# Flamingo block with attention and experts: stores awaited earlier, weight splits spread, and the softmax division on ScalarE

## What was changed

- In stage one the queue's engine waits for the stores of values, tokens and the first three octets of keys before it issues the last four key stores; those four now add to `kt_in`, and ScalarE's wait for a key load asks for 64 more.
- Piece 4 of the next group's weights is split at step 2 of octet 0 and piece 5 at step 3; before, both were split at step 3.
- The first keys are split ahead of the fourth copy of queries, not behind it.
- The probabilities are divided by ScalarE, in four copies with a scale for each partition, not by one multiply on VectorE.
- TensorE's wait for o_lo moves from the middle of the query projection to the end of it, or, in odd steps, to the second head of the output projection. The wait for `added` moves from inside `project_out` to the old place of that wait.

```diff
--- before.py
+++ after.py
@@ -110,7 +110,7 @@
     wq0 = [h.sb(f"wq_{part}0", [P, C, 256], F32R) for part in ("hi", "lo")]
     common.update(w_raw=w_raw, xt0=xt0, wq0=wq0, raw_in=[s.sem(f"raw_in{i}") for i in range(2)],
                   xt_in=[s.sem(f"xt_in{i}") for i in range(2)], w_hi_made=s.sem("w_hi_made"),
-                  w_lo_made=s.sem("w_lo_made"))
+                  w_lo_made=s.sem("w_lo_made"), kt_in=s.sem("kt_in"))
     wq_v = a["L0_xattn_Wq"].rearrange("(c p) (g n) -> g p c n", p=P, g=NKV)
 
     def first_piece(buf):
@@ -225,17 +225,19 @@
                                      ).then_inc(common["raw_in"][i], 16)
                     sp.wait_ge(x_stored[0], 64)
                     sp.dma_start(f32(xt0[:]), scratch["x"][0]).then_inc(common["xt_in"][0], 16)
+                if o == OCTETS - 1:
+                    for i in range(4):
+                        sp.wait_ge(k_stored[i], 16 * (OCTETS - 1))
+                        sp.wait_ge(v_stored[i], 16 * 4 * OCTETS)
+                    for i in range(2):
+                        sp.wait_ge(x_stored[i], 16 * 2 * OCTETS)
                 for g in range(NKV):
 
                     sp.wait_ge(k_copied, UNITS * o + 2 * g + 2)
                     sp.dma_start(scratch["k_full"][g, 2 * o:2 * o + 2].rearrange("q p n -> p q n"),
-                                 k_out[g][:].rearrange("p q b k -> p q (b k)")).then_inc(k_stored[g], 16)
-
-            for i in range(4):
-                sp.wait_ge(k_stored[i], 16 * OCTETS)
-                sp.wait_ge(v_stored[i], 16 * 4 * OCTETS)
-            for i in range(2):
-                sp.wait_ge(x_stored[i], 16 * 2 * OCTETS)
+                                 k_out[g][:].rearrange("p q b k -> p q (b k)")
+                                 ).then_inc(k_stored[g] if o < OCTETS - 1 else common["kt_in"], 16)
+
 
         @block.gpsimd
         def _(pool):
@@ -690,7 +692,7 @@
         ps_y = [b.ps("ps_y0", [P, 512]), ps_y1]
 
         raw_in, xt_in = common["raw_in"], common["xt_in"]
-        kt_in = keep.sem("kt_in")
+        kt_in = common["kt_in"]
         vt_in = keep.sem("vt_in")
         k_hi_made = keep.sem("k_hi_made")
         k_lo_made = keep.sem("k_lo_made")
@@ -739,8 +741,8 @@
                 return [4 + j] if t == 0 and j < 4 else []
             if isinstance(o, int) and o == 3 and 1 <= j <= 4:
                 return [j - 1]
-            if isinstance(o, int) and o == 0 and j in (3, 4):
-                return [4, 5] if j == 3 else [6, 7]
+            if o == 0 and j in (2, 3, 4):
+                return {2: [4], 3: [5], 4: [6, 7]}[j]
             return []
 
         stats, mean_var = common["stats3"], common["mean_var3"]
@@ -858,7 +860,7 @@
                                ACT.Copy).then_inc(q_hi_made, 1)
 
             def keys_hi(quad, quad_parity):
-                act.wait_ge(kt_in, 16 * (quad + 1))
+                act.wait_ge(kt_in, 16 * NKV + 16 * (quad + 1))
                 if not (isinstance(quad, int) and quad < 2):
 
                     act.wait_ge(scored, 4 * quad - 4)
@@ -901,6 +903,10 @@
                         last = act.activation(s_sb[:, i], s_sb[:, i], ACT.Exp, bias=nmax[:, i:i + 1],
                                               accum_out=sums[:, i:i + 1])
                     last.then_inc(exp_made, 1)
+                    act.wait_ge(p_made, 2 * m + 1)
+                    for i in range(4):
+                        last = act.activation(s_sb[:, i], s_sb[:, i], ACT.Copy, scale=rsums[:, i:i + 1])
+                    last.then_inc(p_made, 1)
                 if s.query:
                     if j % 4 == 1:
                         keys_hi(s.quad, (1 + j // 4) % 2)
@@ -916,8 +922,9 @@
             for i in range(4):
                 if i < 3:
                     split_piece(0, i + 1)
+                if i == 3:
+                    keys_hi(0, 0)
                 query_hi(0, 0, i)
-            keys_hi(0, 0)
             values_hi(0, 0)
             over_octets(act, lambda t, o, g: [step(Step(t, j), o, g) for j in range(8)])
             for j in range(4):
@@ -1001,9 +1008,6 @@
                 if s.scores:
                     dve.wait_ge(exp_made, m + 1)
                     dve.reciprocal(rsums[:], sums[:]).then_inc(p_made, 1)
-                    dve.wait_ge(p_made, 2 * m + 1)
-                    dve.tensor_tensor(s_sb[:], s_sb[:], rsums[:].unsqueeze(2).to_broadcast([P, 4, KEYS]),
-                                      ALU.mult).then_inc(p_made, 1)
                     dve.wait_ge(p_made, 2 * m + 2)
                     if s.at_least(1):
                         dve.wait_ge(p_stored, 16 * m)
@@ -1031,8 +1035,9 @@
             for i in range(4):
                 if i < 3:
                     split_piece(0, i + 1)
+                if i == 3:
+                    keys_low(0, 0)
                 query_lo(0, 0, i)
-            keys_low(0, 0)
             values_low(0, 0)
             over_octets(dve, lambda t, o, g: [step(Step(t, j), o, g) for j in range(8)])
             for j in range(4):
@@ -1102,9 +1107,9 @@
                 if o == 0 and s.j in (4, 5):
 
                     pe.wait_ge(w_lo_made, PIECES * g + 6 + 2 * s.half)
-                if s.half == 0 and s.at_least(8):
-                    pe.wait_ge(added, s.pair - 1)
                 for h in range(4 * s.half, 4 * s.half + 4):
+                    if h == 5:
+                        output_copied(s)
                     if h % 4 == 2 and s.m + 1 < STEPS:
 
                         pe.wait_ge(folded, s.m + 1)
@@ -1126,13 +1131,18 @@
                     project_queries(quad_parity, p, 0, range(C))
                     values_ready(s)
                     project_queries(quad_parity, p, 1, range(2))
-                    output_copied(s)
+                    if s.out and s.half == 0 and s.at_least(8):
+
+                        pe.wait_ge(added, s.pair - 1)
                     project_queries(quad_parity, p, 1, range(2, C))
                 for n in front.tiles_in(s):
                     front.turn(pe, n)
                 common["pe_extra"](pe, m)
                 if not s.query:
                     values_ready(s)
+                    if s.out and s.half == 0:
+                        pe.wait_ge(added, s.pair - 1)
+                if s.half == 0 or not s.out:
                     output_copied(s)
                 if s.out:
                     project_out(s, o, g)
```

## The computation

```python
def attention(latents, context):               # latents = layernorm(x): 32 batches x 64 tokens x 512
    hidden = concatenate([context, latents], axis=1)          # 128 keys in each batch
    q = (latents @ Wq).reshape(b, 64, 4, 8, 128)              # 4 key heads, 8 query heads for each
    k = (hidden @ Wk).reshape(b, 128, 4, 128)
    v = (hidden @ Wv).reshape(b, 128, 4, 128)
    scores = einsum('bqhgd,bkhd->bhgqk', q, k) / sqrt(128)
    out = einsum('bhgqk,bkhd->bqhgd', softmax(scores), v)
    return out.reshape(b, 64, 4096) @ Wo

x = x + tanh(g_xattn) * attention(layernorm(x), ctx)
x = x + tanh(g_ffn) * ffn(layernorm(x))        # 16 experts, 2 for each token, and a shared one
```

## Where the time went without the edit

| | |
|---|---|
| median of 3 runs | 1470.88 us (1469.86 to 1471.56) |
| profiled execution, its own time | 1476.83 us |
| its span | 1475.1 us |
| TensorE matmul (PE) busy | 1412.1 us, 96% |
| weight load (PEld) busy | 1250.5 us, 85% |
| VectorE (DVE) busy | 1041.4 us, 71% |
| ScalarE (ACT) busy | 787.5 us, 53% |
| GpSimd (POOL) busy | 193.3 us, 13% |

### Its profile

The page is one execution under the profiler, slowest core; times in us unless marked ns, Lnnn a source line. Parts: engine busy times, 40 slices in busy tenths (PEclk is TensorE's granted clock), DMA queues, the critical chain, the costliest instruction groups (busy, mean ns, idle before and its releaser), DMA issues.

```text
span 1475.1 us, 24373 instructions
## 1 busy us (share of the span) xinstructions
PE 1412.1 (96%) x8624; PEld 1250.5 (85%) x8624; DVE 1041.4 (71%) x1682; ACT 787.5 (53%) x2029; POOL 193.3 (13%) x200
## 2 busy tenths in 40 slices
PE   7999988999999999999899999999999799999995
PEld 6888877999989899999799999989998578898884
DVE  4422227777787877787777778788878678767667
ACT  4212216555565655566555566655555534777760
POOL 0000000000000000000000000000005214778760
PEclk9999999999999999999999999999999999999998
DMA  7576455333453443354433445343332502887519
GB/s 260 161 235 172 123 177 173 125 125 128 159 181 124 154 132 123 124 179 163 132 122 122 145 147 181 126 164 119 123 122 74 177 31 75 302 280 249 181 34 342
DMA packets 189622, 230.98 MB, mean 157 GB/s; under 512 B 22675, under 2 KB 123063, under 8 KB 185418
## 3 DMA queue, kind: packets, MB, share of 16 engines
q1 hardware_dynamic: 179530, 212.77, 44.9%
q0 software_dynamic: 9984, 16.82, 3.5%
HBM read 161.85 MB, written 83.36 MB: 166 GB/s over the span
## 4 chain that ended last, share of the span: by engine, by line
PE 65%; DVE 6%; issue 5%; POOL 4%; DMA 3%; ACT 3%; POOLq 0%; ACTq 0%; DVEq 0%; SPq 0%
PE ps_q L84 8%; PE ps_y L84 8%; PE ps_q L85 8%; PE ps_q L86 8%; PE ps_y L86 8%; PE ps_y L85 7%; PE ps_s L1078 5%; POOL rows_in L1684 2%; PE ps_s L1080 2%; PE ps_o L84 2%; PE ps_o L86 2%; PE ps_o L85 2%; PE bank L84 2%; PE bank L86 2%; PE bank L85 2%
## 5 line engine op out<-in xcount | busy, mean ns | idle before, releaser
L84 PE MATMUL ps_q<-xt,wq_hi 128*128 128x256 f32 x1024 | 298.1, 291 | 10.1 <-DVE o_lo L977 5.6
L85 PE MATMUL ps_q<-xt,wq_lo 128*128 128x256 f32 x1024 | 290.3, 284 | 0.0
L86 PE MATMUL ps_q<-xt,wq_hi 128*128 128x256 f32 x1024 | 290.3, 283 | 0.0
L901 ACT ACTIVATE s_sb<-s_sb,nmax 128x128 f32<-128x128 f32 x512 | 200.4, 394 | 143.7 <-DVE nmax L988 143.7
L84 PE MATMUL ps_y<-wo_hi,o_hi 128*128 128x512 f32 x512 | 204.4, 399 | 4.1 <-DVE o_lo L977 3.4
L84 PEld LDWEIGHTS ps_q<-xt,wq_hi 128*128 128x128 f32 x1024 | 196.3, 192 | 11.9 <-DVE o_lo L977 6.6
L86 PE MATMUL ps_y<-wo_lo,o_hi 128*128 128x512 f32 x512 | 203.5, 397 | 0.0
L85 PE MATMUL ps_y<-wo_hi,o_lo 128*128 128x512 f32 x512 | 202.7, 396 | 0.0
L85 PEld LDWEIGHTS ps_q<-xt,wq_lo 128*128 128x128 f32 x1024 | 196.8, 192 | 0.0
L86 PEld LDWEIGHTS ps_q<-xt,wq_hi 128*128 128x128 f32 x1024 | 196.6, 192 | 0.0
L881 ACT ACTIVATE o_hi<-ps_o 128x512 fp32r<-128x512 f32 x128 | 76.3, 596 | 196.4 <-PE ps_o L86 196.2
(11 more groups left out here) (261 smaller groups left out, 3151.2 us busy)
## 6 DMA issues: line engine op xcount, KB each, us to landing
xt<-x_scratch SPq DMA_DIRECT2D x32, 1024.0 KB, 5.3
p_table<-p_blocks SPq DMA_DIRECT2D x128, 256.0 KB, 2.0
p_lo<-p_table SPq DMA_DIRECT2D x512, 64.0 KB, 2.0
w_raw<-in_L_ffn_ew SPq DMA_DIRECT2D x93, 256.0 KB, 3.5
v_full<-v_out SPq DMA_DIRECT2D x64, 128.0 KB, 2.6
k_full<-k_out SPq DMA_DIRECT2D x16, 512.0 KB, 2.8
w_raw<-in_L_xattn_Wq SPq DMA_DIRECT2D x16, 512.0 KB, 5.8
kt_raw<-k_full SPq DMA_DIRECT2D x32, 256.0 KB, 2.7
```

Of the source, the lines that this page charges most:

```text
L84: pe.matmul(out, w_hi, x_hi, start=first, stop=False)
L85: pe.matmul(out, w_lo, x_hi, start=False, stop=False)
L86: return pe.matmul(out, w_hi, x_lo, start=False, stop=last)
L901: last = act.activation(s_sb[:, i], s_sb[:, i], ACT.Exp, bias=nmax[:, i:i + 1], accum_out=sums[:, i:i + 1])
```

## On the chip

New time over old: 1.0037, so close to no change.

The kernel became slower: 1478.75 us, the median of 13 runs (1474.2 to 1482.13), against 1473.52 us for the kernel before in the same rounds (13 runs, 1469.86 to 1476.92). The ratio is 1.0037, with a 95% interval from 1.0024 to 1.005. The profiled execution spans 1477.1 us (1475.1 before).

The account below looks back on a forecast made before the run. TensorE's matmuls were taken to bind the kernel from 250 to 1130 us. Gains 4.3 + 2.0 + 0.7 less 3.2 gave 3.8 us, plus about 1 us from the clock: 1466.0 us, range 1460.0 to 1471.5.

Parts of the forecast that it names:

- 3.2 us had been set down for it: Division on ScalarE: a loss of 1.2 us at the start and 2 us at the end, 3.2 us in the sum.
- 4.3 at the turns: Turns between head groups: three TensorE waits for o_lo, 5.6 us together, shrink; 4.3 us won.
- 2.0 at the end of stage one: End of stage one: TensorE stands 4.4 us while key stores land; about 2 us of that go.
- 0.7 for the keys: First score waits 2.0 us for kt; with keys ahead of the last query copy, about 0.7 us go.
- 1 of clock: After the stage-one gap the clock falls to half; a shorter fall wins about 1 us more.
- the Wo load at the second turn was to start 1.1 us sooner: Longest o_lo wait: moving one weight split a step ahead starts the Wo load about 1.1 us sooner.
- The step that failed: From 250 to 1130 us TensorE's matmuls bind; work moved between ScalarE and VectorE costs nothing while it keeps its slack.
- The first and last steps: Where the chain binds, the first four and last five steps: division costs 1.2 us and 2 us there.
- Four scaled copies: Division on ScalarE: four copies estimated at 0.8 us, plus two hand-offs; 0.3 us more in each step's chain.
- The rival named: ScalarE falls behind in key and weight split steps, TensorE waits every octet: 1475 us; slower by over 0.2% had 0.09.

## Review

### Why the prediction was wrong

The forecast was 1466.0 us, with 1460.0 to 1471.5 as its range; the measured time is 1478.75 us, slower than before and not faster. The main cause is the division on ScalarE. With the multiply put back on VectorE and all else of the change kept, the kernel took 1465.52 us; the division costs 13.2 us, where 3.2 us had been set down for it. The words used below: a fold is VectorE's sum of two parts of the scores, once in a step; `s_cross` is ScalarE's copy of one of these parts just before; an octet is eight steps, a head group four octets (0 to 3), and a turn the change from one group to the next.

**What holds up.** The earlier store waits, the spread weight splits and the moved wait of TensorE were priced at about 8 us together (4.3 at the turns, 2.0 at the end of stage one, 0.7 for the keys, 1 of clock), and with the multiply on VectorE they win 7.2 us by the medians (1465.52 against 1472.69 us). Step 0 of that run is 4.7 us ahead of before. The three turns (steps 33 to 40, 65 to 72 and 97 to 104) took 7.9 us more than 7.30 us a step before and 2.5 us with the multiply put back, so they give 5.4 us, 4.1 us of it at the second, where before TensorE waited 3.8 us for o_lo. One step of that reckoning did not come true: the Wo load at the second turn was to start 1.1 us sooner, with one weight split moved a step ahead. Counted from the start of `s_cross` in step 65 it started after 22.9 us before, 23.1 us with the multiply put back and 23.7 us in the changed kernel; it took 9.24, 7.79 and 7.98 us. That the turns give as much as forecast is in part luck: the load was also shorter in that execution, which had not been forecast. The gain from the clock is there with the multiply put back: between 200 and 260 us the granted clock was 0.50 for 13.7 us before and 3.4 us in that run. In the changed kernel it was 0.50 for 10.2 us there, so in that execution the division gave most of this gain away again.

**The step that failed** is the first one: that from 250 to 1130 us TensorE alone sets the pace, so that work may go from VectorE to ScalarE for nothing as long as it keeps its slack, and the longer chain costs something in the first and last steps only. The slack was never worked out for the steps that also split weights, and there it did not suffice. In these steps the two engines form a closed loop: VectorE folds the scores and takes the maximum, ScalarE takes the exponentials, VectorE the reciprocal; then comes the division, then the transposes, then the low halves of keys and weights, for which ScalarE must first have made the high ones, then o_lo, and only then the next fold, since each engine works in order. VectorE in the step of the first octet 3 that splits keys and the first Wq piece (step 25), with the multiply on VectorE:

```profile
403.94 0.18 DVE L1006 RECIPROCAL rsums<-sums 128x4 f32<-128x4 f32 x1
404.15 0.69 DVE L1008 TENSOR_TENSOR s_sb<-s_sb,rsums 128x512 f32<-128x512 f32 x1
404.88 0.71 DVE L1013 STREAM_TRANSPOSE p_blocks<-s_sb 128x512 f32<-128x512 f32 x1
405.51 0.65 DVE L946 TENSOR_TENSOR kt<-kt_raw,kt 128x512 fp32r<-128x512 f32 x1
406.08 1.21 DVE L935 TENSOR_TENSOR wq_lo<-w_raw,wq_hi 128x1024 fp32r<-128x1024 f32 x1
407.21 0.68 DVE L980 TENSOR_TENSOR o_lo<-ps_o,o_hi 128x512 fp32r<-128x512 f32 x1
407.82 0.68 DVE L989 TENSOR_TENSOR s_sb<-ps_s,s_cross 128x512 f32<-128x512 f32 x1
```

and the same step of the changed kernel:

```profile
407.82 0.18 DVE L1010 RECIPROCAL rsums<-sums 128x4 f32<-128x4 f32 x1
409.35 0.71 DVE L1014 STREAM_TRANSPOSE p_blocks<-s_sb 128x512 f32<-128x512 f32 x1 [1.35 <-ACT s_sb L908]
409.98 0.65 DVE L950 TENSOR_TENSOR kt<-kt_raw,kt 128x512 fp32r<-128x512 f32 x1
410.82 1.22 DVE L939 TENSOR_TENSOR wq_lo<-w_raw,wq_hi 128x1024 fp32r<-128x1024 f32 x1 [0.18 <-ACT wq_hi L852]
411.96 0.68 DVE L984 TENSOR_TENSOR o_lo<-ps_o,o_hi 128x512 fp32r<-128x512 f32 x1
412.56 0.68 DVE L993 TENSOR_TENSOR s_sb<-ps_s,s_cross 128x512 f32<-128x512 f32 x1
```

From reciprocal to fold it takes 3.88 us with the multiply and 4.74 us with the four copies. VectorE works less and is free later: it stands 1.35 us for the copies, and then 0.18 us for ScalarE's weight split, which had to wait behind the copies too. TensorE needs 7.30 us for a step, 29.2 us for four. Four steps in a row split a piece of Wq. From fold to fold they took 8.71, 7.47, 6.88 and 6.88 us with the multiply, 29.9 us together, and TensorE lost nothing: the lead that VectorE had was enough. With the copies they took 10.14, 8.34, 7.82 and 7.83 us, 34.1 us together. That is more than the lead: steps of 8.29, 8.17 and 7.99 us follow on TensorE, and it loses 2.7 us in this octet.

**Which arm of the loop.** Both, and they overlap. A wait of 0.62 us put into VectorE's stretch, with no more work on any engine than its counterpart, cost 10.1 us (1473.22 against 1463.08 us, with four idle copies on ScalarE in both). Idle copies that held ScalarE for 1.5 us, and that nobody waited for, cost 8.3 us (1473.84 against 1465.52 us); idle copies that held it for 0.8 us cost nothing (1463.08 us). One more pass of 0.69 us on VectorE before the transposes cost 14.5 us (1480.00 against 1465.52 us). The division makes VectorE wait and holds ScalarE at once, and costs 13.2 us. How much of the 13.2 us belongs to each arm can't be told, since they run side by side.

**Where the time is lost.** The two profiled executions are further apart than the medians: their spans are 1477.1 and 1461.2 us, 15.9 us. By the start of `s_cross`, the changed kernel is behind the one with the multiply put back by 0.1 us at step 0, 3.3 at step 8, 6.0 at step 33, 9.3 at step 40, 10.9 at step 65, 13.2 at step 72, 14.6 at step 97, 15.7 at step 120 and 18.5 at step 127. That is 3.2 us in the first steps, 5.6 us in the three octets that split Wq, 6.8 us at the three turns that split Wo, and 2.8 us in the last steps; 2.6 us are made up again in the expert stage, whose code is the same. The first and last steps had been forecast at 1.2 and 2 us; the 12.4 us of octets and turns had been forecast at nothing. Part of the loss at the turns comes by way of the clock: at the first two TensorE waited 2.3 and 2.0 us for wo_lo, and the granted clock was 0.50 for 3.4 us behind each, where with the multiply put back it was 1.00 from 240 to 1167 us. As an estimate, half of 3.4 us, this is at most 1.7 us a turn.

**The sizes in the division.** Four scaled copies were estimated at 0.8 us and 0.3 us more in the chain. They take 1.28 us from first start to last end, and from reciprocal to transposes it is 1.53 us instead of 0.94 us (404.88 - 403.94), 0.6 us more. Both terms were too small, by about 0.4 and 0.3 us a step; 0.8 us is what four copies without a scale for each partition held ScalarE (1.2 us for the four with one, from the first start to the next instruction). The Trainium skill, "ScalarE: Activation LUTs", in "What ACT_TABLE_LOAD costs", gives 186 ns + 0.833 ns for each column for an instruction of ScalarE with immediate operands, and 93 ns more for each operand that is read per partition: 293 and 386 ns for 128 columns as an estimate by that page. The traces agree: 299 ns for the median idle copy without such a scale, 387 ns for the division's.

**The other side.** The rival named was that ScalarE, waiting for the reciprocal, falls behind in the steps that also split keys and weights, with 1475 us (its own terms, 16 octets at 0.5 us and 2 us more at the end on top of 1466, add up to 1476). That was the right place, and the measured 1478.75 us is above it. But the loss was spread over all 16 octets at 0.5 us; the octets without weight splits lose nothing at all, and the three that split Wq lose 1.4 to 2.7 us each, the three turns 1.2 to 3.3 us.

### What to carry to other kernels

Before moving work between two helper engines of a bound engine, walk the closed loop of hand-offs between them in the busiest step, not in a typical one: from one fold to the next here, with every instruction that stands in order between. If the loop is near the period of the bound engine, then work, a wait, or a longer hold on either engine all count, whatever the busy shares say; an engine that gave work away and waits for the result in order is not relieved. When an engine is loaded on purpose, read in the trace for how long it really was: four idle copies held ScalarE for 0.8 us here where 1.5 us was meant, cost nothing, and seemed to clear it.

### What the runs showed of the hardware that had not been expected

A copy of 128 x 128 by ScalarE follows the one before it after 0.20 us without a per-partition scale ((0.90 - 0.30) / 3) and after 0.30 us with one ((1.28 - 0.39) / 3); six of 80 columns with such a scale took 1.62 us. So splitting one pass into small pieces, each with a scale of its own, has a price: the four scaled copies of 128 columns held ScalarE for 1.2 us, where one plain copy of 512 columns behind them (409.22 us) let the next start 0.5 us later (409.74 us). The hand-offs themselves were short: the reciprocal ended at 408.00 us and the first copy started at 408.03.
